# Attention with the row of maxima turned by a transfer, and half of the PV copies on ScalarE

### What does this kernel compute?

```python
def _L0_attn_ref(input_embeds, Wq, bq, Wk, bk, Wv, bv, Wo, bo):
    ...
    q, k, v = (split_heads(q), split_heads(k), split_heads(v))
    q, k = _apply_rope(q, k)
    scale = 1.0 / math.sqrt(HEAD_SIZE)
    scores = jnp.einsum('bhqd,bhkd->bhqk', q, k) * scale
    attn = jax.nn.softmax(scores, axis=-1)
    out = jnp.einsum('bhqk,bhkd->bhqd', attn, v)
    out = out.transpose(0, 2, 1, 3).reshape(B, S, NUM_HEADS * HEAD_SIZE)
    return out @ Wo.T + bo
...
x = _layernorm(x + _L0_attn_ref(x, ...))
x = _layernorm(x + _L0_ffn_ref(x, ...))
```

### What does the change do?

The maxima of head g+1 are no longer transposed on TensorE and copied by ScalarE, except for the very first head. SyncE issues a transposing transfer from `nmax` to `nmax_t`, which gets 128 partitions, as soon as the last maximum is there, ahead of the swap of rotated halves, and then the transfer of the row. The maxima run 14 tiles ahead in place of 13. The spread of the rotated rows of a pair is issued in two parts: head 0's at the end of the odd head before, head 1's at the start of the even one. ScalarE copies the first half of the PV result, after the exponential of step 11, in place of VectorE. GpSimd multiplies by the cosine for K one operation earlier.

```diff
--- before.py
+++ after.py
@@ -40,7 +40,7 @@
 EPS = 1e-5
 LOWEST = 3e38
 SCALE = DH ** -0.5
-LEAD = 13
+LEAD = 14
 PBUF = 8
 HALF = 512
 PRO_ENTRIES = 6
@@ -78,8 +78,6 @@
             found.update({0: ("q", 0, n + 3), 2: ("q", 1, n + 3)})
         if n + 1 < NB * PAIRS:
             found[5] = ("v", 1, n + 1)
-    if g + 1 < NB * NH:
-        found[8] = ("m", 0, 0)
     return found
 
 
@@ -173,7 +171,7 @@
         vt = sb("vt", [P, 2, KT, 2, DH + 1], BF16)
         prob = sb("prob", [P, PBUF, HALF], BF16)
         nmax = sb("nmax", [P, 2, P], BF16)
-        nmax_t = sb("nmax_t", [KT, P], BF16)
+        nmax_t = sb("nmax_t", [P, P], BF16)
         o_sum = sb("o_sum", [P, 2, KT, DH + 1], F32)
         recip = sb("recip", [P, 2, KT], F32)
 
@@ -260,6 +258,7 @@
         rec_done = sem("rec_done")
         out_copied = sem("out_copied")
         scaled = sem("scaled")
+        max_turned = sem("max_turned")
         mrow_in = sem("mrow_in")
         swap_in = [sem("swap_q_in"), sem("swap_k_in")]
         aug_in = [sem("aug_in_first"), sem("aug_in_second")]
@@ -342,7 +341,13 @@
                                  k_aug[ZROW:ZROW + 1, par, 0, :]).then_inc(aug_in[h], 16)
 
             def maxima(par, h):
-                sp.dma_start(q_aug[MROW[h]:MROW[h] + 1, par, h, :], nmax_t[:]).then_inc(mrow_in, 16)
+                sp.dma_start(q_aug[MROW[h]:MROW[h] + 1, par, h, :], nmax_t[0:KT, :]).then_inc(mrow_in, 16)
+
+            def turn_maxima(g):
+
+                sp.wait_ge(max_done, (g + 1) * KT)
+                sp.wait_ge(mrow_in, g * 16)
+                sp.dma_start_transpose(nmax_t[:], nmax[:, g % 2, :]).then_inc(max_turned, 16)
 
             for k in range(2):
                 sp.wait_ge(e_done, k + 1)
@@ -372,27 +377,34 @@
                 sp.dma_start_transpose(attn_t[:, n // PAIRS, n % PAIRS, :].rearrange("p (k t) -> p k t", k=KT),
                                        stage[:, n % 2].rearrange("p k c -> p (k c)")).then_inc(turned[n % 2], 16)
 
+            def spread_next(n, h, g):
+
+
+                for k in range(2):
+                    sp.wait_ge(rope_done[k], n)
+                if g:
+                    sp.wait_ge(e_full, entry(g, 0))
+                spread(n % 2, h)
+
+            spread_next(1, 0, 0)
             for g in range(NB * NH):
                 n = g // 2
                 if g % 2 == 0 and n + 1 < NB * PAIRS:
-                    for k in range(2):
-                        sp.wait_ge(rope_done[k], n + 1)
-                    for h in range(2):
-
-
-                        if h and g:
-                            sp.wait_ge(e_full, entry(g, 0))
-                        spread((n + 1) % 2, h)
+                    spread_next(n + 1, 1, g)
+                if g + 1 < NB * NH:
+                    turn_maxima(g + 1)
                 for turn, (kind, half, to) in sorted(odd_products(g).items()):
                     if kind in "qk" and half:
                         sp.wait_ge(rope_done["qk".index(kind)], to - 1)
                         sp.wait_ge(biased["qk".index(kind)], to - 1)
                         swap("qk".index(kind))
-                    if kind == "m":
-                        sp.wait_ge(e_done, entry(g, turn) + 2)
-                        maxima((g + 1) // 2 % 2, (g + 1) % 2)
+                if g + 1 < NB * NH:
+                    sp.wait_ge(max_turned, g * 16 + 16)
+                    maxima((g + 1) // 2 % 2, (g + 1) % 2)
                 if g % 2 and n:
                     turn_over(n - 1)
+                if g % 2 and n + 2 < NB * PAIRS:
+                    spread_next(n + 2, 0, g)
                 if g < 4:
                     load_later(g)
 
@@ -587,12 +599,8 @@
                         if s in extra:
                             kind, half, n = extra[s]
                             slot = (at + 1) % SLOTS
-                            if kind == "m":
-                                pe.wait_ge(max_done, g * KT + 2 * KT)
                             pe.wait_ge(e_done, slot_free(at + 1))
-                            if kind == "m":
-                                max_tr(slot, (g + 1) % 2)
-                            elif kind == "v":
+                            if kind == "v":
                                 v_mm(slot, half, n // PAIRS, n % PAIRS)
                             else:
                                 qk_mm(slot, kind, half, n // PAIRS, n % PAIRS)
@@ -741,12 +749,10 @@
                 dve.tensor_reduce(nmax[:, hp, q:q + 1], ring[:, r, :], AX.X, ALU.max,
                                   negate=True).then_inc(max_done, 1)
 
-            def copy_out(g, hp, half, first):
-
-                dve.wait_ge(pv_done, g * 16 + half * 8 + 8)
-                if half == 0 and not first:
-                    dve.wait_ge(scaled, g - 1)
-                dve.tensor_copy(o_sum[:, hp, 4 * half:4 * half + 4, :], o_view).then_inc(out_copied, 1)
+            def copy_out(g, hp):
+
+                dve.wait_ge(pv_done, g * 16 + 16)
+                dve.tensor_copy(o_sum[:, hp, 4:8, :], o_view).then_inc(out_copied, 1)
 
             def reciprocals(g, hp):
                 dve.wait_ge(out_copied, g * 2 + 2)
@@ -813,7 +819,7 @@
                     if g == NB * NH - 1 and u == 0:
                         sums_and_moments(0)
                     if u == 1 and g:
-                        copy_out(g - 1, (g + 1) % 2, 1, False)
+                        copy_out(g - 1, (g + 1) % 2)
                     if u == 2 and g:
                         reciprocals(g - 1, (g + 1) % 2)
                     if g == NB * NH - 2 and u == 3:
@@ -825,13 +831,11 @@
                         dve.wait_ge(c_done, 1)
                     if g == NB * NH - 1 and u == 3:
                         normalise(0)
-                    if u == 5:
-                        copy_out(g, g % 2, 0, g < 2)
             x1tb_evac(0)
             dve.wait_ge(x1t_b, 1)
             dve.tensor_copy(x1T[:, 0, :], flipped).then_inc(x1t_r, 1)
             add_logits(0)
-            copy_out(NB * NH - 1, 1, 1, False)
+            copy_out(NB * NH - 1, 1)
             reciprocals(NB * NH - 1, 1)
             sums_and_moments(1)
 
@@ -950,7 +954,7 @@
         def _(act):
             def evac(slot, kind, half, par):
                 if kind == "m":
-                    act.activation(nmax_t[:], row_of_max(slot)[0:KT, :], ACT.Copy).then_inc(e_done, 1)
+                    act.activation(nmax_t[0:KT, :], row_of_max(slot)[0:KT, :], ACT.Copy).then_inc(e_done, 1)
                 elif kind == "v":
                     act.activation(vt[:, par, 4 * half:4 * half + 4, :, 0:DH],
                                    pE[:, slot, :].rearrange("p (k h c) -> p k h c", k=4, h=2),
@@ -960,6 +964,13 @@
                     act.activation(qk_raw[:, k, half * 512:half * 512 + 512], pE[:, slot, :],
                                    ACT.Copy).then_inc(e_done, 1)
 
+
+            def copy_first_half(g):
+
+                act.wait_ge(pv_done, g * 16 + 8)
+                if g > 1:
+                    act.wait_ge(scaled, g - 1)
+                act.activation(o_sum[:, g % 2, 0:4, :], o_view, ACT.Copy).then_inc(out_copied, 1)
 
             act.wait_ge(bias_f, 1)
             for k in range(2):
@@ -1003,10 +1014,10 @@
                             act.wait_ge(swap_in[k], n * 32)
                         if kind == "v" and half == 0 and n > 1:
                             act.wait_ge(pv_done, (g - 1) * 16 + 16)
-                        if kind == "m":
-                            act.wait_ge(mrow_in, g * 16 + 16)
                         act.wait_ge(e_full, at + 2)
                         evac((at + 1) % SLOTS, kind, half, n % 2)
+                    if s == 11:
+                        copy_first_half(g)
 
 
 
@@ -1089,8 +1100,8 @@
                 if g % 2 == 0:
                     rotate_sin(n, 0)
                     bias(n, 1)
+                    rotate_cos(n, 1)
                     rotate_add(n, 0)
-                    rotate_cos(n, 1)
                     if g > 1:
                         scale(g - 1, 1)
                     rotate_sin(n, 1)
```

### What did one profiled run look like?

How to read it: one execution, slowest core, us unless ns; L and a number is a source line. 1 busy time by engine, 2 the same in 40 slices (tenths; PEclk the granted TensorE clock), 3 DMA queues, 4 the chain that set the end, 5 groups by cost and what they waited for, 6 DMA issues and landing times.

```text
span 907.7 us, 20858 instructions
## 1 busy us (share of the span) xinstructions
PE 845.6 (93%) x7993; PEld 525.6 (58%) x8121; DVE 812.5 (90%) x1221; ACT 708.9 (78%) x1397; POOL 629.6 (69%) x399
## 2 busy tenths in 40 slices
PE   3799999999999999999999999999998999999996
PEld 1245555555555555555555555555556788888885
DVE  5989999999999999999999999999995777778874
ACT  2489999999999999999999999999987333333330
POOL 2788888877888888887788888887551454434445
PEclk9999999999999999999999999999999999999998
DMA  5253223333232222333322222223202233332133
GB/s 165 54 155 84 60 60 68 71 75 71 61 71 60 59 60 61 69 73 74 68 67 64 60 60 59 66 65 77 66 14 59 95 94 106 107 88 77 65 102 116
DMA packets 70149, 68.66 MB, mean 76 GB/s; under 512 B 43426, under 2 KB 47778, under 8 KB 69922
## 3 DMA queue, kind: packets, MB, share of 16 engines
q1 hardware_dynamic: 70050, 67.32, 29.9%
HBM read 22.86 MB, written 2.23 MB: 28 GB/s over the span
## 4 chain that ended last, share of the span: by engine, by line
PE 57%; ACT 23%; DVE 10%; issue 4%; POOL 3%; DMA 1%; SPq 1%; ACTq 0%; POOLq 0%; DVEq 0%
ACT prob L996 15%; PE ring L436 15%; PE pE L558 15%; PE pO L464 9%; ACT qk_raw L960 7%; DVE nmax L741 5%; PE ring L629 4%; PE pE L629 4%; PE pE L664 4%; PE pO L664 3%; PE ring L523 1%; PE pE L444 1%; POOL qk_cos L1057 1%; DVE raw_w L842 1%; DMA qk_aug<-qk_aug 1%
## 5 line engine op out<-in xcount | busy, mean ns | idle before, releaser
L741 DVE TENSOR_REDUCE nmax<-ring 128x1 bf16<-128x1024 f32 x512 | 603.9, 1221 | 24.2 <-PE ring L436 24.1
L996 ACT ACTIVATE prob<-pE 128x512 bf16<-128x512 f32 x1024 | 555.5, 610 | 20.7 <-PE pE L558 10.2
L558 PE MATMUL pE<-qk_aug 128*128 128x512 bf16 x901 | 326.9, 381 | 29.4 <-ACT prob L996 17.4
L436 PE MATMUL ring<-qk_aug 128*128 128x512 bf16 x1019 | 307.6, 384 | 12.0 <-DMA qk_aug<-qk_rope 6.4
L464 PEld LDWEIGHTS pO<-vt,prob 128*128 128x128 bf16 x4096 | 198.4, 98 | 111.3 <-DVE o_sum L749 14.2
L464 PE MATMUL pO<-vt,prob 128*128 128x65 bf16 x4096 | 228.9, 194 | 0.6 <-DVE o_sum L749 0.4
L1057 POOL TENSOR_TENSOR qk_cos<-qk_raw,cos 128x1024 bf16<-128x1024 bf16 x62 | 131.6, 2124 | 16.8 <-DVE qk_rope L736 12.3
L558 PEld LDWEIGHTS pE<-qk_aug 128*128 128x128 bf16 x1024 | 94.7, 97 | 81.2 <-ACT prob L996 60.1
L436 PEld LDWEIGHTS ring<-qk_aug 128*128 128x128 bf16 x1024 | 88.0, 97 | 92.1 <-DVE nmax L741 29.1
L1068 POOL TENSOR_TENSOR qk_rope<-qk_cos,qk_swap 128x1024 bf16<-128x1024 bf16 x62 | 131.6, 2123 | 11.0 <-DMA qk_aug<-qk_aug 5.4
L1061 POOL TENSOR_TENSOR qk_swap<-qk_swap,sin 128x1024 bf16<-128x1024 bf16 x62 | 131.7, 2125 | 7.9 <-DMA qk_swap<-qk_raw 7.9
(11 more groups left out here) (154 smaller groups left out, 810.9 us busy)
## 6 DMA issues: line engine op xcount, KB each, us to landing
qk_swap<-qk_raw SPq DMA_DIRECT2D x128, 128.0 KB, 2.3
qk_aug<-qk_rope SPq DMA_DIRECT2D x128, 128.0 KB, 2.4
arena<-gates SPq DMA_DIRECT2D x64, 256.0 KB, 5.2
out_dram<-sum SPq DMA_DIRECT2D x7, 256.0 KB, 2.3
raw_w<-in_w_upT SPq DMA_DIRECT2D x4, 384.0 KB, 3.4
qk_aug<-nmax_t SPq DMA_DIRECT2D x64, 2.0 KB
xtok<-in_xtok SPq DMA_DIRECT2D x1, 1024.0 KB
qk_aug<-qk_aug SPq DMA_DIRECT2D x62, 2.0 KB, 1.9
```

The lines of the kernel that those rows point to most:

```text
L436: mm = pe.matmul(ring[:, r, half * 512:half * 512 + 512], q_aug[:, par, h, q * P:q * P + P], k_aug[:, par, h, half * 512:half * 512 + 512] ...
L558: pe.matmul(pE[:, at % SLOTS, :], k_aug[:, par, h, kt * P:kt * P + P], q_aug[:, par, h, qh * HALF:qh * HALF + HALF], start=True, stop=True ...
L741: dve.tensor_reduce(nmax[:, hp, q:q + 1], ring[:, r, :], AX.X, ALU.max, negate=True).then_inc(max_done, 1)
L996: act.activation(prob[:, s % PBUF, :], pE[:, at % SLOTS, :], ACT.Exp, scale=SCALE).then_inc(e_done, 1)
```

### What were the times without the change?

| | before |
|---|---|
| median of 3 runs | 910.62 us (909.84 to 910.89) |
| profiled execution, its time | 909.48 us |
| its span in the trace | 907.7 us |
| busy share: TensorE, VectorE, ScalarE, GpSimd | 93%, 90%, 78%, 69% |
| granted TensorE clock, mean | 0.996 |
| large transpose by transfer (`arena<-stage`), issue to landing | 3.1 us |
| spread of rotated rows (`qk_aug<-qk_rope`), issue to landing | 2.4 us |

### What did the forecast say?

ScalarE and VectorE were taken to limit attention together, ScalarE being the floor after the change. Heads at 10.22 us meant 4 to 5 us less in all, the prologue about 1 us more: 907.0 us forecast, between 901.5 and 914.0.

### What happened to the run time?

The edit hardly moved the run time (-0.16%).

| | before | after |
|---|---|---|
| median of 20 runs each | 909.72 us (908.20 to 911.51) | 908.62 us (905.75 to 909.61) |
| ratio after to before | | 0.9984, 95% interval 0.9977 to 0.9991 |
| span of the profiled execution | 907.7 us | 906.9 us |

The medians differ by 1.1 us (0.12%), the means by 1.5 us, which is the 0.16% of the ratio: a difference that the runs resolve, but only a quarter to a third of the 4 to 5 us that were forecast.

What follows compares the result with a forecast made beforehand.

Steps and rivals of the forecast that it cites:

- ScalarE's busy time is a floor of 10.0 us, and with the copy 10.15: Attention heads: ScalarE's busy time, up 0.12 us to about 10.15, is the new floor; at most 0.14 us a head winnable.
- the rival: Attention heads: ScalarE already sets the pace, each of 64 takes 0.12 us more; about 919 us, 914 with half; slower 0.25.
- ScalarE and VectorE limit the kernel together: Attention stage: in 120 us ScalarE is busy 116.87 us and VectorE 117.27, against TensorE's 114.69.
- VectorE loses a copy and is then clearly not the limit: Attention heads: VectorE loses one copy of 419 ns a head, going from 10.0 to 9.6 us a head.
- A head falls by 0.07 us: Attention heads: from about 10.3 to 10.22 us by closing idle gaps, ScalarE keeping some 0.08 us idle; 4 to 5 us in all.
- The row of maxima stays off the path: Attention, next head's maxima: two transfers, about 3.1 us and 2 or more, end near 314.5, before the first product at 315.78.
- The longer lead costs about 1 us in the prologue: Prologue: the longer lead of the maxima adds one more reduction, about 1 us.
- The strongest way to the other side: Attention heads: ScalarE sets the pace, gaps stay, 0.12 us more in each of 64, plus prologue; about 919 us; slower 0.25.

### Why the prediction held in the total and failed in its main steps

Measured are 908.6 us against 907.0 forecast, in the range of 901.5 to 914.0, and faster as forecast; but by 1.1 us between the medians (0.12%; by the means 0.16%, ratio 0.9984) and not by 4 to 5. That the total came out is in good part luck: the range was wide enough to hold the kernel before as well, two of the steps that sized the gain were wrong, and gains and losses that the prediction didn't see cancelled. A change of less than 0.2% had been given a chance of 0.2, one of more than that 0.55.

**The cause of the outcome.** Turning the row of maxima by a transfer won 0.04 us in every steady head: with the row turned on TensorE again such a head takes 10.302 us, with the transfer 10.259. Taking a copy off VectorE won 0.34 us in each of the few heads near the end where VectorE sets the pace (9.80 to 9.46 us), and nothing in the steady ones. Together some 3.9 us from the fourth head to the last exponential. Nearly all of it, 3.8 us, was lost at the start: 0.9 us because the first exponential came later, behind a prologue with one more reduction (no run took the longer lead back), and 2.9 us between it and the fourth head. There the first of these transposes is issued just ahead of the swap of Q, the transfer of Q's rotated halves that GpSimd waits for; the last part of the swap landed 4.31 us after its issue in place of 2.31 and put back GpSimd's work on Q and K for the third pair of heads, and with it the row of the second head. With that one transpose issued after the swap had landed, and all else as changed, the kernel took 906.24 us, 0.32% under the kernel before (ratio 0.9968, 0.9956 to 0.998), and the fourth head began 35.91 us after the first exponential in place of 39.20.

**"ScalarE's busy time is a floor of 10.0 us, and with the copy 10.15": wrong.** This step sized both the gain and the rival. ScalarE was busy 116.87 of 120 us before, but busy isn't full: consecutive exponentials overlap, and stretched by waiting on TensorE they still cover the time. ScalarE's timeline in the changed kernel (start, us, how many):

```profile
311.19 1.61 ACT L1007 ACTIVATE prob<-pE 128x512 bf16<-128x512 f32 x3
312.62 0.67 ACT L959 ACTIVATE vt<-pE 128x512 bf16<-128x512 f32 x1
313.10 3.63 ACT L1007 ACTIVATE prob<-pE 128x512 bf16<-128x512 f32 x6
```

Three exponentials that found their tiles ready started every 0.48 us (311.19 to 312.62); of the next six some waited for TensorE, so that they took 3.53 us from 313.10 to the copy at 316.63, 0.59 each, and the engine counts as busy through nearly all of it. At 0.48 us an instruction, 16 exponentials and three copies of other products are about 9.1 us of a 10.26 us head, and the new copy adds 0.26 us from its start to the next (316.63 to 316.89). So ScalarE still had some 0.8 us of room in the steady head, of which only 0.25 shows as idle, and the new copy, 382 ns long for an estimate of 385, fitted in: left out altogether, it changed a head by nothing (10.259 us). The Trainium skill (ScalarE: Activation LUTs, "What ACT_TABLE_LOAD costs") says that back-to-back activations overlap by about 93 ns; the trace agrees in kind and measures more, 0.59 to 0.65 us for one exponential and 0.48 us from start to start, an overlap of 0.11 us or more.

**"ScalarE and VectorE limit the kernel together": wrong in the steady heads.** TensorE's work is the one of the three that a head paid for. With its products for the maxima cut to 448 of 512 columns (0.43 us a head) a head fell by 0.205 us to 10.054, and the kernel to 893.4 us; with the copy put back on VectorE, and with it left out altogether, a head stayed at 10.259. Why only half of the 0.43 us came back is open. TensorE's row, 114.69 of 120 us busy before, looked the least full of the three, but the chain that ended last in the kernel before (240 to 480 us) had 63% on TensorE, 35% on ScalarE and nothing on VectorE:

```profile
by line: ACT prob L996 24.3%; PE ring L436 24.0%; PE pE L558 23.4%; PE pO L464 14.2%; ACT qk_raw L960 10.4%; issue 1.7%; PE pE L444 1.1%; PE pE L459 0.6%; ACTq L1008 0.4%
```

It points away from VectorE; between the other two it decides nothing by itself, since in the changed kernel, hardly faster, it had 58% on ScalarE. The Trainium skill (Perfetto Trace Analysis, "Identifying the Most-Contended Engine") calls matmul busy time a poor measure of how close that engine is to its limit, because pipelined matmuls look smaller in a trace; the traces agree that it tells little: the row read between 116.7 and 117.9 in kernels that ran at the same 10.259 us a head, and 117.55 at 10.054.

**"VectorE loses a copy and is then clearly not the limit": right, but it hadn't been before.** It had been in the heads near the end alone, which bring no Q and K products for later pairs. The prediction reckoned one price for 64 heads and didn't look at those by themselves. There VectorE was busy all of the time, before and after:

```profile
656.00:675.00 19.00, 18.31 (x193) 9.97 (x194) 19.00 (x23) 17.88 (x36) 8.90 (x4) 1.00 0.14 29
```

```profile
657.00:675.00 18.00, 17.61 (x191) 9.69 (x192) 18.00 (x21) 17.34 (x35) 8.25 (x4) 1.00 0.16 34
```

so the copy (0.42 us long, 0.34 from its start to the next instruction's) came off the head whole, 9.80 to 9.46 us. With the copy back on VectorE those heads returned to 9.79 us.

**"A head falls by 0.07 us": 0.03 measured**, and for another reason: the transpose with its slot and ScalarE's copy of it fell away, which was worth 0.043 when put back. Fuller use of ScalarE was not it, as lightening ScalarE alone gave nothing.

**"The row of maxima stays off the path": right in the steady heads**, where the row's transfer left at 315.42 in one head, and from 240 to 480 us no product waited for it. It was judged for the row alone. What it missed is that the transpose is issued next to the swap that GpSimd waits for, and that in the first head GpSimd's chain is the path.

**"The longer lead costs about 1 us in the prologue": right for the lead** (0.9 us to the first exponential), but it was put down as the whole cost of the start, where 2.9 us followed. The 0.9 us is one trace against one; the eight kernels of this study that have the longer lead spread over 1.0 us there.

**The strongest way to the other side, ScalarE's copy adding 0.12 us to each head, didn't happen** for the reason above.

**What stays open is how the transpose makes the swap late.** Being in flight together doesn't decide it. With the products for the maxima over 448 keys the transpose landed at 39.22, after both parts of the swap were issued (38.27 and 38.83), and the swap was in time. With the second head's row sent ahead of the swap, the transpose had landed at 39.72, before the swap was issued at 40.53, and the swap was late, up to 3.06 us. Nor did the swap's data run slower in the changed kernel: from its first issue to its last packet but four (and their end mark) it took 2.55 us (38.37 to 40.92), as in the kernel before (37.10 to 39.65).

What the traces show in this stretch is a load of 16 KB of instructions, one packet on one of the 16 DMA engines. In the changed kernel it ran from 40.30 to 42.01, and four of the swap's packets ran only after it, one by one, from 41.99 to 42.80. In the four kernels with the swap in time the load began no earlier than the swap's last packet ended: at 39.89 after 39.65 in the kernel before, at 41.23 after 41.06 with the row turned on TensorE, at 41.09 after 40.73 with the transpose held back, at 40.88 just as it ended over 448 keys. In four of the five with a late swap the load began before the swap's packets were through; in the fifth, with the transpose issued right behind the swap, it began at 42.18, 0.4 us after the swap's data, with the transpose's packets in between. So the load is the likelier thing that holds the swap up, and the place of the transpose shifts the two against each other. Only the transpose was moved by an experiment; the load wasn't, and what sets its time isn't known.

### What carries over to other kernels?

A busy share of 97% on an engine whose instructions overlap isn't a floor: compare the start-to-start time of instructions that found their input ready with that of instructions that waited, and take the shorter one as the engine's price. Work out the gain by stage, steady heads, first heads and last heads each by what ends last there, since one price for all 64 missed both the gain at the end and the loss at the start. And a transfer that is moved can cost more than its own latency: look at what is issued and in flight around it, loads of instructions too, above all in the start, where one late landing starts a chain that nothing else hides.

### What did the runs show of the hardware that was not expected?

A 128x128 bf16 transpose by transfer took 1.1 to 1.2 us to issue and 2.26 us (median of 63) to land, where one eight times as large took 3.1 us. A load of 16 KB of instructions held back four 2 KB packets of the swap, and the landing came 4.31 us after the issue in place of 2.31. In the first 640 us, the large transposes left out, 39 transfers landed more than 3.1 us after their issue in the changed kernel, against 20 before, with 63 transposes more; 35 and 16 of them overlapped a load of instructions. ScalarE copied 260 fp32 columns from PSUM in 382 ns where VectorE took 419.
